# A hybrid block of mamba, linear attention and two expert layers: folded latent weights, a rewritten linear layer, ten steps of unread products, new orders

**Profiler page.** One profiled execution on the slowest core, in us unless ns is written; L12 is line 12 of the kernel. 1 busy time (PEld: TensorE's weight loads), 2 busy tenths in 40 slices (PEclk: granted clock), 3 DMA queues, 4 the chain that ended last, 5 costly groups with the idle time before them and its releaser, 6 DMA issues.

```text
span 297.9 us, 4441 instructions; the slowest of 8 cores (292.5 to 297.9 us)
## 1 busy us (share of the span) xinstructions
PE 255.9 (86%) x1553; PEld 201.6 (68%) x1553; DVE 235.0 (79%) x365; ACT 189.8 (64%) x433; POOL 210.2 (71%) x120
## 2 busy tenths in 40 slices
PE   8987678988879988989888999789787777989995
PEld 3444567666669878878776887489455665988693
DVE  6738688799999998995898785569438899999672
ACT  1499999999988698922743482835355356467511
POOL 1210889697976977999889879536539447979665
PEclk9985758888888886888888889999877999999999
DMA  6805022263542352400000000000000000000011
GB/s 140 236 17 141 2 77 59 77 108 76 101 94 54 109 105 71 73 0 1 0 2 0 2 1 0 2 0 3 0 0 0 0 2 0 2 0 3 0 36 36
DMA packets 7814, 12.14 MB, mean 41 GB/s; under 512 B 934, under 2 KB 3110, under 8 KB 7664
## 3 DMA queue, kind: packets, MB, share of 16 engines
q1 hardware_dynamic: 7792, 11.87, 17.3%
HBM read 11.27 MB, written 0.59 MB: 40 GB/s over the span
## 4 chain that ended last, share of the span: by engine, by line
PE 33%; ACT 22%; DVE 19%; POOL 13%; issue 7%; DMA 3%; SPq 1%; DVEq 0%; POOLq 0%; ACTq 0%
PE bank L1234 22%; DVE hs L825 7%; PE bank L1238 7%; ACT d_a L1100 5%; ACT b_u L1118 4%; POOL q_arena L553 3%; POOL weighed L654 3%; DMA rows<-in_rows 3%; ACT q_arena L1015 2%; POOL q_arena L541 2%; PE bank L1368 2%; DVE q_arena L940 1%; DVE q_stats L738 1%; PE bank L1242 1%; POOL q_rstd L610 1%
## 5 line engine op out<-in xcount | busy, mean ns | idle before, releaser
L654 POOL TENSOR_TENSOR weighed<-hs,c_sb 128x1024 f32<-128x1024 f32 x32 | 75.8, 2378 | 15.2 <-DVE hs L825 9.5
L825 DVE TENSOR_TENSOR_SCAN hs<-d_a,bank 128x1024 f32<-128x1024 f32 x32 | 72.5, 2281 | 7.5 <-PE bank L1368 3.7
L1234 PEld LDWEIGHTS bank<-late,q_arena 128*128 128x128 f32 x388 | 49.8, 204 | 8.9 <-ACT q_arena L1210 3.0
L1234 PE MATMUL bank<-late,q_arena 128*128 128x128 f32 (+1 forms) x388 | 52.0, 288 | 3.4 <-ACT q_arena L1210 1.6
L1100 ACT ACTIVATE d_a<-q_arena,middle 128x511 f32<-128x511 f32 x64 | 42.1, 711 | 6.5 <-DVE hs L825 6.5
L1238 PE MATMUL bank<-early,weighed 128*128 128x128 f32 x256 | 40.1, 312 | 5.6 <-POOL weighed L654 5.5
L1238 PEld LDWEIGHTS bank<-early,weighed 128*128 128x128 f32 x256 | 34.1, 158 | 11.0 <-POOL weighed L654 10.1
L1238 PE MATMUL bank<-early,q_arena 128*128 128x128 f32 x288 | 37.5, 289 | 2.6 <-ACT q_arena L1179 1.9
L1238 PEld LDWEIGHTS bank<-early,q_arena 128*128 128x128 f32 x288 | 34.9, 149 | 4.3 <-issue 3.4
L1118 ACT ACTIVATE b_u<-q_arena 128x256 f32<-128x256 f32 x80 | 33.4, 494 | 0.0
L558 POOL TENSOR_TENSOR q_arena<-q_arena 128x2048 f32<-128x2048 f32 x7 | 28.5, 4078 | 5.0 <-ACT q_arena L1183 5.0
(11 more groups left out here) (170 smaller groups left out, 430.8 us busy)
## 6 DMA issues: line engine op xcount, KB each, us to landing
c_sb<-c_rows SPq DMA_DIRECT2D x32, 256.0 KB, 4.0
late<-in_late SPq DMA_DIRECT2D x1, 1061.0 KB
q_xin<-in_x SPq DMA_DIRECT2D x2, 256.0 KB, 5.8
out<-q_xa SPq DMA_DIRECT2D x4, 128.0 KB, 2.1
rows<-in_rows SPq DMA_DIRECT2D x1, 336.0 KB, 9.2
early<-in_early SPq DMA_DIRECT2D x1, 325.0 KB, 5.2
middle<-in_middle SPq DMA_DIRECT2D x1, 273.0 KB, 5.7
spread<-in_spread SPq DMA_DIRECT2D x1, 132.0 KB
```

The source lines that it names most:

```text
L654: pool.tensor_tensor(weighed[:, k % 2, :, :], hs[:, k % 2, :, :], c_sb[:, k % C_SLOTS, None, :].broadcast_to([P, HALVES, TOK]), ALU.mult) \
L825: dve.tensor_tensor_scan(hs[:, k % 2, :, :].rearrange("p h t -> p (h t)"), d_a[:, k % 2, :, :].rearrange("p h t -> p (h t)"), input_of(g). ...
L1234: return pe.matmul(out, lhsT, rhs, start=start, stop=stop)
```

**Timings so far.**

| | us |
|---|---|
| time, median of 3 runs | 299.04 (298.81 to 302.13) |
| time of the profiled execution | 299.64 |
| its span, slowest core | 297.9 (cores: 292.5 to 297.9) |
| PE busy | 255.9 (86%) |
| PE weight load busy | 201.6 (68%) |
| DVE busy | 235.0 (79%) |
| POOL busy | 210.2 (71%) |
| ACT busy | 189.8 (64%) |
| mean granted TensorE clock, slowest core | 0.862 of full speed |

**Reference program.**

```python
x = x + mamba(layernorm(x))
x = x + ffn(layernorm(x))
x = x + linear_attention(layernorm(x))
x = x + ffn(layernorm(x))

def ffn(x):
    h = rmsnorm(x, gamma1)
    q = h @ Wq + bq
    kv = (h @ Wdown + bdown) @ Wup + bup        # 128 -> 64 -> 256
    k, v = split(kv per head)
    att = softmax(q k^T / sqrt(8))              # over the 16 heads of one token
    x = x + (att v) @ Wo + bo
    h2 = rmsnorm(x, gamma2)
    gate = softmax(h2 @ Wg + bg)                # 8 experts, all used
    return x + sum_e gate_e * (h2 @ We_e)

def linear_attention(x):
    q = elu(x @ Wq + bq) + 1;  k = elu(x @ Wk + bk) + 1;  v = x @ Wv + bv
    k = k / sqrt(sum(k * k per head) + 1e-6)
    y = x + ((q k^T) v per head) @ Wo + bo
    return layernorm(y) * gamma + beta
```

**Patch.** The keys and values are projected straight from the 128 normalized features. The product of the two weights and the bias row are made once on the chip during m1 (two products, three copies by ScalarE, two steps of VectorE), the bias split into three bf16 parts which are added by four small products; the latent's product and copy go from each of the four ffn layers. In the linear layer, elu(x) + 1 is min(exp(x), 1) joined by a maximum with x + 1, the 1 being in the bias row, so that both Relu passes go; the inverse root has two refinements in place of three, with its sums in PSUM; the first half of the layer's end is written to PSUM too; and the normalized input is added by turning its turned copy back instead of by a product with the identity. The small row products of m are 128 rows deep, the rest of the rows being zeros. Four steps after l0's input and six after l1's each put two unread bf16 products of 512 columns into TensorE's plan. One early table load of ScalarE, placed in c0, goes. All four plans have new orders, and the first input normalization of sequence 0 moves from VectorE to ScalarE, that of sequence 1 from ScalarE to VectorE. Work between GpSimd and VectorE is in part handed out anew by the plans, as `a0.pv:1` to GpSimd.

```diff
-m0.nT m0.tap m0.rows_hi m0.rates m0.conv:0 m0.conv:1 m0.z:0 m0.z:1 m1.nrm m0.bc m0.dt_low m0.rows_mid m0.soft:0
-l1.q_exp c0.v l1.k_sq c0.st:0 c0.prob:0 l1.kvo m0.silu_set c0.nrm c0.prob:1 c0.st:2 c0.st:3 c0.prob:2 c1.scaled
+m0.nrm m0.nT m0.tap m0.rows_hi m0.rates m0.conv:0 m0.conv:1 m0.z:0 m0.z:1 m0.rows_mid m0.bc m1.nT m0.dt_low m0.soft:0
+m1.decay:6 m1.bu:8 m1.bu:9 m1.decay:7 m1.decay:8 a0.scaled m0.fold_hi m1.decay:9 m1.bu:11 m1.decay:10 a0.hT m1.bu:12
+m0.fold_mid m1.decay:11 m1.bu:14 m1.decay:12 m1.decay:13 a0.q m1.bu:15 m1.decay:14 m1.decay:15 a0.k a0.v a0.st:1
...
+l0.fill:0 c0.turn l0.fill:1 l0.fill:2 l0.fill:3 c0.k c0.q l1.turn l1.k l1.q c0.v l1.v c0.score:0 c0.back:0 l1.kv
+l1.kvp l1.base l1.out l1.fill:0 c0.score:2 c0.score:3 c0.back:2 c0.back:3 l1.fill:1 l1.fill:2 l1.fill:3 l1.fill:4
+l1.fill:5 c0.sum:0 c1.turn c1.q c1.k c1.v c0.sum:1 c0.rt c0.sum:3 c0.ot:2 c0.base1 c1.score:0 c0.proj c1.back:0
...
+RSQRT_GAINS = (1.000877, 1.000000577)
...
+UP = (("k", D), ("v", D), ("k_heads", D), ("v_features", D), ("down", D), ("down_bias", 96))
+PLUS_ONE = ("l_bq", "l_bk")
...
+                if step == "fold":
+
+                    dve.wait_ge(s_rows_vector.sem, s_rows_vector.at("low"))
+                    dve.wait_ge(s_fold_scalar.sem, s_fold_scalar.at("hi"))
+                    dve.scalar_tensor_tensor(rows_rest[:, 0:4 * D], kv_parts[:, :], minus_rest[:, 0:1], bank[0:96, s.high, :],
+                                             ALU.mult, ALU.add).then_inc(s_fold_vector.sem, 1)
+                if step == "fold_low":
+                    dve.wait_ge(s_fold_scalar.sem, s_fold_scalar.at("mid"))
+                    dve.tensor_tensor(kv_parts[64:96, :], rows_rest[64:96, 0:4 * D], kv_parts[64:96, :], ALU.subtract) \
+                        .then_inc(s_fold_vector.sem, 1)
...
-                    dve.scalar_tensor_tensor(s.k_tok[:, :, :], by_tile(high), 0.0, s.k_exp[:, :, :],
-                                             ALU.max, ALU.add).then_inc(s.l_vector.sem, 1)
+                    dve.scalar_tensor_tensor(s.k_tok[:, :, :], s.k_exp[:, :, :], 1.0, by_tile(high),
+                                             ALU.min, ALU.max).then_inc(s.l_vector.sem, 1)
                 if step == "q":
                     dve.wait_ge(s.l_scalar.sem, s.l_scalar.at("q_exp"))
-                    dve.scalar_tensor_tensor(s.qT, bank[:, low, :], 0.0, s.q_exp, ALU.max, ALU.add) \
+                    dve.scalar_tensor_tensor(s.qT, s.q_exp, 1.0, bank[:, low, :], ALU.min, ALU.max) \
                         .then_inc(s.l_vector.sem, 1)
                 if step == "k_rstd":
 
+                    sums, moved = of_heads(s, 0), of_heads(s, 1)
                     dve.wait_ge(s.l_scalar.sem, s.l_scalar.at("k_squared"))
                     link(dve, s.steps, dve.tensor_reduce(
-                        s.k_ss, s.k_sq.rearrange("p c (h e) -> p (c h) e", e=HD), AX.X, ALU.add))
-                    link(dve, s.steps, dve.tensor_scalar(s.k_ss, s.k_ss, RMS_EPS, None, ALU.add))
-                    link(dve, s.steps, dve.tensor_scalar(s.k_y.bitcast(I32), s.k_ss.bitcast(I32), -0.5,
+                        sums, s.k_sq.rearrange("p c (h e) -> p (c h) e", e=HD), AX.X, ALU.add))
+                    link(dve, s.steps, dve.tensor_scalar(sums, sums, RMS_EPS, None, ALU.add))
+                    link(dve, s.steps, dve.tensor_scalar(s.k_y.bitcast(I32), sums.bitcast(I32), -0.5,
                                                          float(0x5F3759DF), ALU.mult, ALU.add))
-                    for n in range(3):
+                    for n, gain in enumerate(RSQRT_GAINS):
                         if n:
                             dve.wait_ge(s.steps.sem, s.noted["k_rstd"])
-                        link(dve, s.steps, dve.tensor_tensor(s.k_a, s.k_y, s.k_y, ALU.mult))
-                        link(dve, s.steps, dve.scalar_tensor_tensor(s.k_a, s.k_a, -0.5, s.k_ss, ALU.mult, ALU.mult))
-                        s.noted["k_rstd"] = note(s.steps, dve.scalar_tensor_tensor(s.k_y, s.k_a, 1.5, s.k_y, ALU.add, ALU.mult))
+                        link(dve, s.steps, dve.tensor_tensor(moved, sums, s.k_y, ALU.mult))
+                        link(dve, s.steps, dve.scalar_tensor_tensor(moved, moved, -0.5 * gain, s.k_y, ALU.mult, ALU.mult))
+                        s.noted["k_rstd"] = note(s.steps, dve.scalar_tensor_tensor(s.k_y, moved, 1.5 * gain, s.k_y,
+                                                                                   ALU.add, ALU.mult))
...
-                        ins = dve.scalar_tensor_tensor(s.lin[:, c, :], bank[:, low, c * D:(c + 1) * D], s.mv[:, c, 0:1],
+                        ins = dve.scalar_tensor_tensor(by_tile(low)[:, c, :], by_tile(low)[:, c, :], s.mv[:, c, 0:1],
                                                        spread_of["l_gamma"], ALU.subtract, ALU.mult)
                     link(dve, s.steps, ins)
                     dve.wait_ge(s.rstd_ready.sem, SCALED_OF["l_out"])
                     for c in range(TILES):
-                        ins = dve.scalar_tensor_tensor(s.xl[:, c, :], s.lin[:, c, :], s.rstd[:, c:c + 1],
+                        ins = dve.scalar_tensor_tensor(s.xl[:, c, :], by_tile(low)[:, c, :], s.rstd[:, c:c + 1],
...
+                if step == "fold_w":
+
+                    act.wait_ge(s_fold.sem, s_fold.at("w"))
+                    act.activation(conv_in_w[:, :], bank[:, s.high, :], ACT.Copy).then_inc(s_fold_scalar.sem, 1)
+                if step == "fold_hi":
+                    act.wait_ge(s_fold.sem, s_fold.at("b"))
+                    act.activation(kv_parts[:, :], bank[0:96, s.high, :], ACT.Copy).then_inc(s_fold_scalar.sem, 1)
+                if step == "fold_mid":
+                    act.wait_ge(s_fold_vector.sem, s_fold_vector.at("rest"))
+                    act.activation(kv_parts[:, :], rows_rest[:, 0:4 * D], ACT.Copy).then_inc(s_fold_scalar.sem, 1)
...
-                    link(act, s.scalar_steps, act.activation(s.k_exp[:, :, :], by_tile(s.high), ACT.Relu, scale=-1.0))
-                    act.activation(s.k_exp[:, :, :], s.k_exp[:, :, :], ACT.Exp, scale=-1.0) \
+                    act.activation(s.k_exp[:, :, :], by_tile(s.high), ACT.Exp, bias=minus_one[:, :]) \
                         .then_inc(s.l_scalar.sem, 1)
                 if step == "q_exp":
                     act.wait_ge(s.l_tensor.sem, s.l_tensor.at("q"))
-                    link(act, s.scalar_steps, act.activation(s.q_exp, bank[:, s.low, :], ACT.Relu, scale=-1.0))
-                    act.activation(s.q_exp, s.q_exp, ACT.Exp, scale=-1.0).then_inc(s.l_scalar.sem, 1)
+                    act.activation(s.q_exp, bank[:, s.low, :], ACT.Exp, bias=minus_one[:, :]).then_inc(s.l_scalar.sem, 1)
...
-                if step == "lat":
-                    act.wait_ge(s["lat_projected"].sem, s["lat_projected"].at(p))
-                    act.activation(s.latT[0:LAT, :], bank[0:LAT, high, :], ACT.Identity, bias=f_bdown[:, 0:1]) \
-                        .then_inc(s["lat_ready"].sem, 1)
...
+            def by_folded(b, lhsT, kinds):
+
+                for c, n in enumerate(kinds):
+                    mm(bank[:, b, D * c:D * c + D], ones[:, 0:P], kv_parts[:, D * n:D * n + D], c == 0, False)
+                for c, n in enumerate(kinds):
+                    ins = mm(bank[:, b, D * c:D * c + D], lhsT[:, P * c:P * c + P], w_kv[:, n, :], False, c == TILES - 1)
+                return ins
...
-                    mm(bank[:, low + h, :], dt_w[96:96 + RANK + 1, P * h:P * h + P], s.dt_lo[96:96 + RANK + 1, :]) \
+                    mm(bank[:, low + h, :], dt_w[:, P * h:P * h + P], s.dt_lo[:, :]) \
...
+                if step == "fold_w":
+
+                    pe.wait_ge(s_late.sem, 3 * 16)
+                    pe.wait_ge(s_ytc.sem, s_ytc.at(b))
+                    mm(bank[:, high, :], w_up["down"][0:LAT, :], up[0:LAT, 0:4 * D]).then_inc(s_fold.sem, 1)
+                if step == "fold_b":
+                    pe.wait_ge(s_fold_scalar.sem, s_fold_scalar.at("w"))
+                    mm(bank[0:96, high, :], w_up["down_bias"], up[:, 0:4 * D]).then_inc(s_fold.sem, 1)
...
+                if step == "fill":
+
+                    pe.wait_ge(s.l_normed.sem, 1)
+                    for _ in range(2):
+                        mm(bank[:, s.extra + 1, :], ones[:, 0:P], ones[:, :])
...
-                    mm(bank[:, low, :], ident, s.l_nrm[:, :, :], False, False)
+                    for c in range(TILES):
+                        add_turned(bank[:, low, P * c:P * (c + 1)], s.l_nT[:, P * c:P * (c + 1)], False, False)
...
-                if step == "lat":
-                    pe.wait_ge(s["hT_ready"].sem, s["hT_ready"].at(p))
-                    pe.wait_ge(s_late.sem, 4 * 16)
-                    mm(bank[0:LAT, high, :], w_late["f_wdown"], s.hT).then_inc(s["lat_projected"].sem, 1)
...
-                    pe.wait_ge(s["lat_ready"].sem, s["lat_ready"].at(p))
-                    for c in range(TILES):
```

(95 more changed lines are left out.)

87 lines of the change are left out of this document (30 added, 57 removed).

**Forecast.** It took c0 with l1 as a chain of short steps, nothing saturated. Savings of 2.3 + 1.0 + 1.2 + 0.8 + 1.7 + 1.5 less 1.5 give 7.0 us: 299.0 becomes 292.0 us, range 287.5 to 297.5.

**After the run.** The edit saved 5.9% of the run time.

| | before | after |
|---|---|---|
| time, median of 4 runs each | 300.59 us (298.81 to 302.43) | 281.59 us (281.02 to 288.03) |
| ratio after to before | | 0.941, 95% interval 0.939 to 0.944 |
| spans of the 8 cores, profiled execution | 292.5 to 297.9 us | 278.4 to 279.2 us |
| mean granted TensorE clock of the cores | 0.862 to 0.953 | 0.972 to 0.986 |

One run of the changed kernel (288.03 us) had one die at a lower clock and is left out of the ratio. The forecast was 292.0 us, with a range of 287.5 to 297.5. The kernel gained 19.0 us where 7.0 us were forecast, and the measured time lies outside the range.

A forecast was written before the change was run, and what follows sets the result against it.

The forecast's parts named there:

- The step of 64 columns falls to 0.2 us: 1.7 us: In l1, the step that took 1.94 us, ending with GpSimd's product, should fall to some 0.2 us with data in PSUM.
- The clock stays at full speed: 1.5 us: In c0 with l1, TensorE's 13.67 us of work shrink by a quarter at full clock, half in the chain: 1.5 us.
- the unread products fill the gaps: Unread products fill TensorE's gaps ahead of c0 with l1, so its clock may stay at full speed, worth 1.5 us.
- The latent of c0 2.3 us, of c1 1.0 us: Latent product and copy go: c0 saves 2.7 us less 0.4 us of bias products, c1 about 1 us, a0 and a1 nothing.
- Two Relu passes 1.2 us, a refinement 0.8 us: In l1, two Relu passes of 0.63 us go, and one refinement of three steps near 0.22 us, with its gaps.
- The fold costs the scans 1.5 us: Two VectorE steps and three ScalarE copies join the scans, each estimated at 0.7 us; VectorE is busy there, so 1.5 us.

**Why the forecast of 292.0 us was wrong.**

**The step that failed.** The forecast summed what the code saves, 7.0 us, and had no term for the new orders of the four engines. On one chip the changed code under the old orders took 289.14 us beside 297.29 us of the kernel before, 8.2 us less. The changed kernel without its unread products took 282.77 us there, another 6.4 us less; besides the new orders only the unread products part these two. Together that is 14.5 us, where the far end of the range allowed 11.5. The 19.0 us between the two kernels' own runs (300.59 and 281.59 us) also hold a low clock that some cores of the kernel before had there.

**The main cause of the gain.** It is that the chain of c0, the second ffn of sequence 0, beside l1, the linear layer of sequence 1, lost its waits and its low clock. The changed code under the old orders brought this stage from 29.6 us at a granted clock of 0.83 to 23.5 us at 1.00, 6.1 of its 8.2 us; the new orders brought it to 20.7 us and took the rest of their share elsewhere. What the new orders need is the new places of three small tiles of the linear layer: the inverse root's sums, its intermediate, and the first half of the layer's end, all moved from SBUF to PSUM. Neither orders nor places bring the gain alone. The new orders under the old code took 311.00 us beside 297.29 us of the kernel before, and the new places under the old orders and the old code 0.994 (0.988 to 1.001) of its time. In the changed kernel, moving nothing but the three tiles back to SBUF gave 305.95 us beside 302.66 us of the kernel before. On cores with a granted clock of 0.94 or more that kernel's spans were 293.2 to 296.5 us, those of the kernel before 290.4 to 296.7 us, and those of the changed kernel 278.1 to 279.9 us: the places are needed for all of the gain. New orders and new places without the rest of the code weren't run.

The new orders put three of GpSimd's products of c0 back to back, 10.93 us, beside l1. A small step of VectorE with its inputs in SBUF there lasts until the GpSimd operation ends: 1.96, 3.59 and 1.22 us were measured where the same steps with an input in PSUM take 0.23, 0.22 and 0.23 us, and 4.22 us in place of 1.13 us at the layer's end. The Trainium skill, "SBUF — State Buffer", section "Who interferes with whom", says that a VectorE instruction in a mode that uses both of its ports and a GpSimd one block each other for the whole instruction, that one with two inputs in SBUF contends with a GpSimd instruction that reads SBUF, and that one with at most one SBUF input outside these modes does not contend. The traces agree: in l1 the small elementwise steps with all inputs in SBUF were held until a GpSimd operation ended, the same steps with an input in PSUM were not, nor was a reduction from SBUF (0.68 us).

**"The step of 64 columns falls to 0.2 us: 1.7 us."** Right in mechanism and in size for that step: 1.94 us became 0.23 us. But the same three places, put alone into the kernel before, gave a ratio of 0.994, not told from nothing. Their worth lies in the order that they allow, and the forecast priced them only in the order that it saw.

**"The clock stays at full speed: 1.5 us", half of the work's shrinkage.** Mis-sized. The forecast took it from 18 us of a stage that is 29.6 us long, c0 beside l1, from the end of a1 to the end of l1's output; by its own words it would be 13.67 / 4 / 2 = 1.7 us. In one execution of the kernel before with only the three places changed, this stage took 29.9 us on a core at a granted clock of 0.77 and 25.0 us on another at 1.00, 4.9 us. The kernel before has 29.6 us there at 0.83, the changed one 20.7 us at 1.00. That "the unread products fill the gaps" was no cause in the new order: without them all cores still had 20.7 us at 1.00. Nor did they hold the clock where the chain had waits: with the three tiles back in SBUF it fell to 0.72 to 0.84 with the unread products in place. What they do under the old orders wasn't tried alone.

**"The latent of c0 2.3 us, of c1 1.0 us."** Too high in the first. With the latent put back into the changed kernel, c0 with l1 took 22.1 us in place of 20.7 us, both at full clock, so 1.4 us, and the rest about 0.7 us more. The whole kernel took 292.91 us, but its cores ran a0 at a clock of 0.82 to 0.84, so the latent's worth there stays open.

**"Two Relu passes 1.2 us, a refinement 0.8 us."** Somewhat high. The old linear layer with its longer steps took 34.0 us in c0 with l1, against 32.6 us with only the old places, so 1.4 us there for all of the length; beside a1, where the forecast had no term, 30.0 against 28.2 us.

**"The fold costs the scans 1.5 us."** Near: with the changed code under the old orders the last scan ended at 130.8 us, the mean of eight cores, against 129.4 us before. With the new orders it ended at 127.0 us.

**Why the sum still came near 8.2 us.** By luck in part, as two errors cancel. Under the old orders and at full clock, c0 with l1 took 25.0 us with only the three places changed and 23.5 us with all of the code. So the latent, the Relu passes and the refinement together brought 1.5 us in this stage, where the forecast had 2.3 + 1.2 + 0.8 = 4.3 us, and the clock brought more than its 1.5 us. Two table loads of ScalarE, 1.28 us each, left the stage too; what they are worth wasn't tried alone.

**Where the rest of the orders' share went.** On core 0, from the changed code under the old orders to the whole change, the scans got 3.6 us shorter, a0 2.0 us longer, a1 with l0 3.9 us shorter and c0 with l1 2.8 us shorter (23.5 to 20.7 us). In the last, VectorE makes l1's input normalization 2.7 us behind the data, where ScalarE, in the old order, made it 3.4 us behind them with the changed code and 5.7 us in the kernel before. Which moves made the others wasn't parted.

What sets the low clock of some cores is left open. In the profiled execution before, cores 2 and 3 had 0.82 in a0 and 51.8 and 52.0 us for it, the others 46.4 to 47.9 us; in that of the changed kernel none had it, but in another run of it two cores had 0.88 over the whole and 286.2 us. The kernel with the three tiles back has the changed kernel's instructions up to l0, and four of its cores had 0.80 to 0.84 there, four 0.97; so the level isn't fixed by the program alone.

**What to carry to other kernels.**

Before VectorE and GpSimd are scheduled side by side, keep an input of each small VectorE step of a chain in PSUM, or see that no long GpSimd operation runs beside it: here steps of 0.2 us with their inputs in SBUF took up to 3.59 us. A change of places may be worth nothing in the present order and everything in the next, so price it together with the order that it frees. When a forecast covers new orders of all engines, give them a term or a wider range; their sign can depend on the code that comes with them, here 13.7 us more without it and 6.4 us less with it.
